# Second attention stage: the matmuls that spread the row maxima contract over 128 rows instead of 16

**Profiler page.** The page is one execution under the profiler, slowest core; times in us unless marked ns, Lnnn a source line. Parts: engine busy times, 40 slices in busy tenths (PEclk is TensorE's granted clock), DMA queues, the critical chain, the costliest instruction groups (busy, mean ns, idle before and its releaser), DMA issues. The chain is left out here.

```text
span 1792.8 us, 23948 instructions
## 1 busy us (share of the span) xinstructions
PE 1587.4 (89%) x8671; PEld 1212.9 (68%) x8671; DVE 1165.9 (65%) x2387; ACT 937.1 (52%) x1626; POOL 595.0 (33%) x401
## 2 busy tenths in 40 slices
PE   6869989999888898998997894899992999999998
PEld 3546456666654477777775563688881899999997
DVE  5854577767642489899897347555547766666665
ACT  4631345555543588888886552322211566666664
POOL 1000000000001244444444124354530666666664
PEclk9979989999988999899899566799995899999999
DMA  3040100000001000000000400000003111111000
GB/s 136 2 159 0 56 0 1 0 1 1 1 1 71 1 1 1 1 1 1 1 1 29 195 1 1 1 1 1 1 1 120 48 48 48 48 48 48 1 1 24
DMA packets 16548, 49.24 MB, mean 27 GB/s; under 512 B 3880, under 2 KB 4784, under 8 KB 14512
## 3 DMA queue, kind: packets, MB, share of 16 engines
q1 hardware_dynamic: 15280, 47.20, 7.5%
q10 hardware_dynamic: 1152, 0.53, 0.1%
HBM read 46.67 MB, written 1.05 MB: 27 GB/s over the span
## 5 line engine op out<-in xcount | busy, mean ns | idle before, releaser
L2420 DVE SCALAR_TENSOR_TENSOR x_sb<-bank,SC_late_sb,x_sb 128x256 f32<-128x256 f32 x512 | 206.3, 476 | 128.8 <-PE bank L2351 128.8
L2456 POOL TENSOR_TENSOR l_a_lo_sb<-SC_late_sb,l_a_hi_sb 128x512 fp32r<-128x512 f32 x136 | 177.7, 1308 | 63.9 <-ACT SC_late_sb L2441 63.9
L1496 POOL MEMSET ctx_sb<- 90x2048 f32 x1 | 1.8, 1801 | 516.7 <-POOLq L901 516.7
L2436 ACT ACTIVATE SC_late_sb<-bank 128x512 f32<-128x512 f32 x136 | 80.2, 590 | 143.2 <-PE bank L2337 143.2
L2351 PE MATMUL bank<-l_w_hi_sb,l_a_hi_sb 128*128 128x256 f32 x544 | 153.7, 282 | 1.3 <-DVE x_sb L2415 1.3
L2351 PE MATMUL bank<-l_w_hi_sb,l_a_lo_sb 128*128 128x256 f32 x544 | 153.9, 283 | 0.0
L2351 PE MATMUL bank<-l_w_lo_sb,l_a_hi_sb 128*128 128x256 f32 x544 | 153.9, 283 | 0.0
L1510 POOL TENSOR_TENSOR WB_sb<-l_keyexp_sb 128x1035 f32<-128x1035 f32 x32 | 61.5, 1942 | 243.0 <-DVE WB_sb L1451 94.9
L2447 POOL TENSOR_TENSOR l_w_lo_sb<-WA_late_sb,l_w_hi_sb 128x512 fp32r<-128x512 f32 x68 | 88.4, 1302 | 116.7 <-DVE l_w_hi_sb L2373 116.7
L1562 ACT ACTIVATE WA_sb<-bank,l_negm_sb 128x1024 f32<-128x1024 f32 (+1 forms) x96 | 102.5, 1103 | 22.1 <-PE bank L1332 22.1
L2337 PE MATMUL bank<-l_xT_hi_sb,l_w_hi_sb 128*128 128x512 f32 x272 | 107.4, 395 | 0.0
(11 more groups left out here) (396 smaller groups left out, 4252.1 us busy)
## 6 DMA issues: line engine op xcount, KB each, us to landing
WA_late_sb<-experts SPq DMA_DIRECT2D x68, 256.0 KB, 2.6
WB_sb<-l_gu SPq DMA_DIRECT2D x1, 5632.0 KB, 19.5
WB_sb<-l_dn SPq DMA_DIRECT2D x1, 3072.0 KB, 26.3
ctx_sb<-ctx SPq DMA_DIRECT2D x2, 1024.0 KB, 6.7
WB_sb<-l_w SPq DMA_DIRECT2D x2, 1024.0 KB
WA_sb<-l_wq SPq DMA_DIRECT2D x1, 2048.0 KB, 11.7
WA_sb<-l_wo SPq DMA_DIRECT2D x1, 2048.0 KB, 18.1
WB_sb<-l_up_e SPq DMA_DIRECT2D x1, 2048.0 KB, 9.3
```

The source lines that it names most:

```text
L2420: last = nc.vector.scalar_tensor_tensor(k.x[:, t, :], src[:, m * D:(m + 1) * D], route[:, t, i - R_SHC:i - R_SHC + 1], k.x[:, t, :], ALU.m ...
L2436: nc.scalar.activation(r[:, g % 4, :], bank[g % 4][:], ACT.Relu).then_inc(relu_used, 1)
L2456: nc.gpsimd.tensor_tensor(aT[1][:, i % R_AHEAD, ts], sq[:, g % 4, :], aT[0][:, i % R_AHEAD, ts].bitcast(F32), ALU.subtract).then_inc(a_lo_ ...
```

**Old kernel.**

| | before |
|---|---|
| Median of 3 runs | 1794.99 us (1792.39 to 1797.42) |
| Profiled execution: time, span | 1794.66 us, 1792.8 us |
| Mean granted TensorE clock, share of full speed | 0.911 |
| TensorE busy, share of span | 1587.4 us, 89% |
| VectorE / ScalarE / GpSimd busy | 65% / 52% / 33% |
| The changed matmuls | from 1000.4 to 1082.9 us of the span |
| Their profiler records | 128 (two for each of 64 matmuls), 629 ns median |

**Task.**

```python
ig = (x @ Wi + bi).transpose(0, 2, 1)[..., None]
fg = (x @ Wf + bf).transpose(0, 2, 1)[..., None]
...
log_D = log_fg + jnp.transpose(ig, (0, 1, 3, 2))
max_log_D = jnp.max(log_D, axis=-1, keepdims=True)
D = jnp.exp(log_D - max_log_D)
qk = jnp.einsum('bhsd,bhtd->bhst', qh, kh) / jnp.sqrt(jnp.asarray(dh, q.dtype))
C = qk * D
normalizer = jnp.maximum(jnp.abs(C.sum(-1, keepdims=True)), jnp.exp(-max_log_D))
Cn = C / (normalizer + EPS)
h = jnp.einsum('bhst,bhtd->bhsd', Cn, vh)
```

**Change tried.** The weights of each spreading matmul become the whole 128-row column of the identity, broadcast over 128 columns, and the moving operand becomes all 128 partitions of `negM`. The rows outside the wanted one meet zeros. The number of matmuls, their output, their place in the order and every wait stay as they are.

```diff
                 for e in range(2):
-                    row = 32 * b
-                    h = 8 * c + 2 * j + e
+                    row = 32 * b + 8 * c + 2 * j + e
                     last = nc.tensor.matmul(bank[4 + n % 2][:, e * S:(e + 1) * S],
-                                            k.ident[row:row + A_NH, row + h:row + h + 1].to_broadcast([A_NH, P]),
-                                            negM[row:row + A_NH, :], start=True, stop=True)
+                                            k.ident[:, row:row + 1].to_broadcast([P, P]), negM, start=True, stop=True)
                 last.then_inc(mb_full, 1)
```

**After the run.** Run time went down by 0.75%.

| | before | after |
|---|---|---|
| Median | 1794.58 us (4 runs, 1792.39 to 1797.42) | 1782.37 us (4 runs, 1777.15 to 1782.88) |
| Profiled span | 1792.8 us | 1775.2 us |
| Mean granted clock | 0.911 | 0.93 |
| TensorE busy | 1587.4 us | 1567.7 us |

The ratio is 0.9925, 95% interval 0.9905 to 0.9945: 0.75% or 12.2 us faster.

A forecast was written before the change was run, and what follows sets the result against it. TensorE was taken to bound the stage: some 8 us at the low clock plus eight units, 64 to 69 us, end it near 1074 to 1077 instead of 1090 us. Saving 13 to 16 us gave 1781 us, range 1770 to 1794.

The forecast's parts named there:

- TensorE sets the pace of the stage: From 1000 to 1050 us TensorE is busy 48.92 of 50 us, while ScalarE has 26.57 us of work.
- The clock is low because the work is on small tiles, not because the engine idles: From 1000 to 1050 us, the granted clock of 0.50 was read as the price of 16- or 32-row or 32-column work.
- the sign: The clock first rises after 1050 us, where the full 128 by 128 transposes join; read as pointing to small tiles.
- Full-array matmuls spread over the stage lift the clock and hold it: The spreading matmuls, 51.0 us of records, become full-array work spread evenly over the stage, so the clock rises.
- A changed matmul costs the same by itself: The change removes no work; four spreading records take 1.91 us at the low clock and 1.02 us at the full one.
- The overlap with the products is lost: Spreading matmuls no longer overlap products of other row groups, 28.3 us of records for the 256-column ones.
- 8 to 8.6 us a unit at full clock: Each of eight units: spreading groups plus about 4.5 us more for products, values and transposes; 64 to 69 us altogether.
- the range of 3.4 to 4.1: Time in us at full clock for a unit's four groups of four spreading records.
- Some 8 us of the start at the low clock: The stage's first some 8 us still run at the low clock; the stage then ends near 1074 to 1077 us.
- the 13 to 16 us: Gain forecast for the stage, ending near 1074 to 1077 us instead of 1090.
- All of it reaches the end: Nothing after the stage overlaps with it, so its 13 to 16 us reach the end, less stretches of fallen clock.
- The strongest way to the other side, a clock that stays low, 1812 us: Clock stays at 0.50 whatever the rows; lost overlap adds some 3 us a unit in the first five units.

**Why the prediction was right.**

The prediction was 1781 us (1770 to 1794), faster with a chance of 0.84. Measured were 1782.37 us and a ratio of 0.9925.

**The main cause is TensorE's clock.** Before, the stage kept TensorE busy 48.92 of 50 us and had a granted clock of 0.50 (1.2 GHz); after, the clock was 0.99 over the same stretch, and seven units took 62.2 us in place of 75.4. Three runs tie it to the clock. With only the first eight of the 64 spreading matmuls on 128 rows the clock rose to 1.00 and fell back to 0.50 by 1016 us, where it stayed for over 30 us with the engine busy all the time; 0.19% was left of the gain. With every second matmul on 128 rows the clock stayed at 0.50 until 1041 us and nothing was gained (ratio 1.0005). With those two put together, four matmuls more than every second one, the clock was 1.00 from 1010 to 1040 us and the whole gain was there (0.9931).

Point by point:

- *TensorE sets the pace of the stage.* Right. With the kernel before and 32 extra matmuls of 128 rows the stage was 25.2 us longer, and two units at the low clock with four extra matmuls between them were 15.2 us apart in place of 8.6.
- *The clock is low because the work is on small tiles, not because the engine idles.* Right as to this stage. The Trainium skill, TensorE: Matmul & The Clock Gate, Part 1, section What's actually happening, says that "the default state is throttled, and activity releases the throttle", and ties it to how busy the engine has lately been. By busy time alone this stage would have run at full clock from the start, and there would have been nothing to gain. Here the trace disagrees: TensorE was busy 97.8% of 50 us (48.92 of 50) at 0.50, and after the first four spreading matmuls on 128 rows, 3.62 us against 3.78 us on 16 rows, the clock rose to 1.00 in the changed kernel and not in the one before. The measurement decides: work on 16 or 32 rows did not count like full-array work. That the tiles of 128 rows by 32 columns (`values`) belong with the small ones, as the prediction had it, is not shown. In the kernel before, with every second matmul changed and with 64 rows, the clock, read in windows of 1 us, first rose within 0.5 us of the end of a run of `values` (1055.4, 1041.6 and 1040.0 us). Other such runs didn't raise it, as the one from 1027.4 to 1030.2 us before. The first full transposes, in which the prediction saw the sign, came at 1055.3 us in the kernel before, but only at 1058.8 and 1057.9 us in the other two, so a rise doesn't need them.
- *Full-array matmuls spread over the stage lift the clock and hold it.* Right for 64 of them, but looser than the truth. Every second one on 128 rows, 64 rows in each, or one full matmul beside two small ones all left the clock at 0.50 for 30 us and more, and these kernels were the same or slower (ratios 1.0005, 1.0026, 1.0139). What the change has and they lack is an opening of eight matmuls that are all on 128 rows, ahead of the first products. For every second matmul, adding it was enough (0.9931); for 64 rows and for the extra matmuls that wasn't tested.
- *A changed matmul costs the same by itself.* Right at the low clock and nearly so at the full one: eight records took 3.62 us on 128 rows and 3.78 us on 16 at 0.50, and four took 1.13 us on 128 and 1.02 us on 16 at 1.00. The Trainium skill, TensorE: Matmul & The Clock Gate, section Why this matters for your kernels, says that a single matmul on 32 rows takes the time of one on 128 and that the gain of few rows lies in tiles that run at once. The traces agree: the times alone are those above, and 16-row matmuls ran beside products before the change while 128-row ones took turns with them. Alternating costs more than either: a group of four records with both kinds took 2.37 us at the low clock, against 1.91 us on 16 rows.
- *The overlap with the products is lost.* Right, and its price depends on the clock. At full clock, VectorE's first two multiplications of a unit were 1.65 us apart before (1057.45 to 1059.10 us) and 2.13 us apart after (1023.24 to 1025.37 us), so about 0.5 us is lost there, and I take as much for the like place ahead of the first multiplication. At the low clock, with 64 rows and no overlap left, the first two units were 12.9 us apart against 8.6 us, 4.3 us more (an estimated 0.6 us of it for the four groups of a unit, each 2.07 us on 64 rows and 1.91 on 16).
- *8 to 8.6 us a unit at full clock.* Too low: from unit 1 on the units took 8.7 to 9.6 us. Groups of four spreading records came out at 1.06 us, 4.2 us a unit, just above the range of 3.4 to 4.1; products (two at 1.06, one at 0.65), values (1.44) and, in the later units, transposes (some 0.7, as units with them took 9.6 us and units without 8.9) are 4.9 us in place of 4.5, and TensorE waits 0.36 us a unit for VectorE to free a bank.
- *Some 8 us of the start at the low clock.* Too high: in the changed kernel the clock turned within 5 us of the first spreading matmul. These two errors offset each other, and the 13 to 16 us that were forecast for the stage came out as 16.2 us, just above them; that the size fits is in part luck. The forecast's own sum, 8 us and eight units of 8 to 8.6 us from 1000 us on, ends at 1072 to 1077 us, not at 1074 to 1077, so its gain reached to 18 us.
- *All of it reaches the end.* Nearly: 1.7 us of 16.2 were given back after the stage. The next stage, whose instructions didn't change, took 1.4 us more in both traces of the changed kernel and not in that of the kernel with eight changed matmuls. In its first 20 us of matmuls the clock was 0.83 and 0.84 against 0.89. That the clock's rise fell on another moment is what the numbers suggest; it wasn't tested. Between medians the gain was 12.2 us, and 13.1 us when both kernels ran again.
- *The strongest way to the other side, a clock that stays low, 1812 us.* It didn't happen to this change, but the mechanism is real: every second matmul on 128 rows, 64 rows in each, and 32 extra matmuls all stood at 0.50 for 30 us and more, with less overlap. Its price was set too low: some 3 us a unit were forecast, and the first unit with 64 rows paid 4.3. Five units at 3 us would also give 1810 us rather than 1812, and at 4.3 us, an estimate from that unit, 1816.

**What to carry to other kernels.**

Where TensorE is busy all the time, look at the granted clock before counting instructions: here matmuls on 16 and 32 rows kept it at half, and widening a contraction with rows that meet zeros took seven units from 75.4 to 62.2 us, although it cost the overlap. It pays only if the clock really comes: a change of the same kind to every second matmul gave nothing, because at the low clock the lost overlap and the alternation of row counts cost what the later rise of the clock gave back. In this kernel it took both a run of full-array matmuls at the head of the stage and more of them in the rest of it. Read the clock in windows of 2 to 10 us over the whole stage.

**What the runs showed of the hardware that was not expected.**

- The clock fell from 1.00 to 0.50 within some 4 us (1014 to 1018 us) with TensorE busy 3.94 of 4 us, after a wait of 0.83 us, when the work had turned to 16- and 32-row tiles. It then stood at 0.50 until 1050 us although the engine never idled.
- The same mixture, every second spreading matmul on 128 rows, stood at 0.50 for 30 us from a low start and at 1.00 for 30 us from a high one. The two kernels differ in four of the first eight matmuls alone.
- Alternating row counts is dear by itself: four records of 16 rows took 1.91 us at the low clock, two of 128 and two of 16 rows 2.37 us.
- 64 rows were worse than both 16 and 128: 1799.05 us against 1795.13 and 1782.07 us.
- A stage with a fixed program ahead of it started anywhere between 977.6 and 984.5 us; 3 us of the difference between two single traces mean nothing.
